# Order of the fading factor's difference and the slots' exponential in a graph softmax kernel

**Trace summary.** One profiled execution on the slowest core, in us unless ns is written; L12 is line 12 of the kernel. 1 busy time (PEld: TensorE's weight loads), 2 busy tenths in 40 slices (PEclk: granted clock), 3 DMA queues, 4 the chain that ended last, 5 costly groups with the idle time before them and its releaser, 6 DMA issues.

```text
span 2618.5 us, 37987 instructions
## 1 busy us (share of the span) xinstructions
PE 1880.0 (72%) x5814; PEld 706.3 (27%) x5815; DVE 1989.2 (76%) x3269; ACT 1458.7 (56%) x4999; POOL 1289.6 (49%) x1520
## 2 busy tenths in 40 slices
PE   2445676577982577787887777877888877888855
PEld 1111111132341133233333333333333333333322
DVE  5678999752011588888888888888898898988866
ACT  5124444210001576676777767777776776776643
POOL 2200000425556566656666657666666665666650
PEclk9789989788975699999999989999998998998877
DMA  2000000000001000000000000000000000000000
GB/s 31 17 23 4 0 0 0 2 10 17 11 13 15 9 10 10 9 10 9 10 9 10 9 10 9 10 9 10 9 10 9 10 10 9 9 10 9 9 5 7
DMA packets 85243, 25.74 MB, mean 10 GB/s; under 512 B 61677, under 2 KB 82271, under 8 KB 85087
## 3 DMA queue, kind: packets, MB, share of 16 engines
q0 software_dynamic: 36672, 18.09, 5.7%
q1 hardware_dynamic: 48463, 6.91, 1.8%
q10 hardware_dynamic: 80, 0.43, 0.1%
HBM read 22.73 MB, written 2.51 MB: 10 GB/s over the span
## 4 chain that ended last, share of the span: by engine, by line
issue 29%; DVE 25%; PE 23%; DVEq 17%; ACT 3%; POOL 1%; another core or an unknown queue 1%; DMA 1%; ACTq 0%; POOLq 0%; PEldq 0%; PEld 0%
PE pair L820 9%; DVE eo L1471 6%; DVE hot L1197 4%; DVEq L1490 4%; PE pw L711 3%; DVE eo L1514 2%; DVE eo L1505 2%; PE pw L807 2%; PE pw L708 2%; PE pw L707 2%; DVE top L1486 2%; ACT eo L1021 2%; DVE top L1491 2%; DVE bank L1499 2%; DVEq L1503 1%
## 5 line engine op out<-in xcount | busy, mean ns | idle before, releaser
L626 POOL DMA_INDIRECT nbr<-table,rec x928 | 961.0, 1036 | 527.3 <-ACT eo L1021 274.0
L820 PE MATMUL pair<-eo,ident 128*128 128x512 f32 x1856 | 890.0, 625 | 12.4 <-issue 7.7
L1021 ACT ACTIVATE eo<-pw,nbr 128x32 f32<-128x32 f32 x3712 | 694.3, 371 | 83.1 <-issue 66.9
L1471 DVE TENSOR_TENSOR eo<-pw,nbr 128x1024 f32 (+1 forms) x348 | 412.5, 1218 | 169.3 <-PE pw L807 94.4
L820 PEld LDWEIGHTS pair<-eo,ident 128*128 128x128 f32 x1856 | 366.2, 201 | 494.9 <-issue 479.6
L807 PE MATMUL pw<-wk,termsT 100*128 100x512 bf16 x928 | 307.5, 417 | 249.8 <-issue 173.8
L1197 DVE TENSOR_SCALAR hot<-iota_key,near_key 128x500 bf16<-128x500 f16 x974 | 273.8, 346 | 59.3 <-issue 31.9
L1010 ACT ACTIVATE eo<-eo 128x2048 f32<-128x2048 f32 x116 | 221.5, 1910 | 107.4 <-DVE eo L1505 85.1
L1514 DVE TENSOR_TENSOR eo<-eo x232 | 272.7, 1216 | 5.9 <-issue 4.0
L1505 DVE TENSOR_TENSOR eo<-eo,bank (+1 forms) x116 | 265.3, 2287 | 10.7
L672 PE MATMUL bank<-hot 128*128 128x500 bf16 x488 | 146.7, 414 | 145.4 <-DVE hot L1197 93.1
(11 more groups left out here) (245 smaller groups left out, 1815.6 us busy)
## 6 DMA issues: line engine op xcount, KB each, us to landing
nbr<-table,rec POOLq DMA_INDIRECT x928
rec<-unit_recs SPq DMA_DIRECT2D x116, 8.0 KB
attr<-in_edge_attr_dram,rec POOLq DMA_INDIRECT x116
unit_recs<-place SPq DMA_DIRECT2D x27, 64.0 KB
shared<-key_row SPq DMA_DIRECT2D x1, 1600.0 KB, 6.7
counts<-in_dst_dram SPq DMA_DIRECT2D x1, 448.0 KB
counts<-in_src_dram SPq DMA_DIRECT2D x1, 448.0 KB
place<-in_src_dram,at_i POOLq DMA_INDIRECT x26, 2.6
```

Source lines behind the costliest of these rows:

```text
L626: pool.indirect_dma_start(nbr[:, b, j * FEAT:(j + 1) * FEAT], None, table, bass.IndirectOffsetOnAxis(ap=rec[:, b, j:j + 1], axis=0)).then_ ...
L820: mm = pe.matmul(total, ident[:], eo[:, ring, j * 2 * CH:(j + 1) * 2 * CH], start=False, stop=(j == SLOT - 1), skip_group_check=True)
L1021: done = act.activation(eo[:, ring, lo:lo + wide], pw[:, j - 4, c * wide:(c + 1) * wide], ACT.Copy, scale=nbr[:, held, j * FEAT + c:j * FE ...
L1471: dve.tensor_tensor(eo[:, bass.ds(ring, 1), k * 4 * CH:(k + 1) * 4 * CH] .rearrange("p r (c f) -> p (r c) f", f=2 * FEAT), pw[:, 2 * (k % ...
```

**Timings so far.**

| | before |
|---|---|
| time, median of 3 | 2403.3 us (2400.13 to 2404.92) |
| profiled execution, span | 2618.5 us |
| VectorE (DVE) busy | 1989.2 us, 76% |
| TensorE (PE) busy | 1880.0 us, 72% |
| ScalarE (ACT) busy | 1458.7 us, 56% |
| GpSimd (POOL) busy | 1289.6 us, 49% |
| mean granted TensorE clock | 0.897 |

**Task.**

```python
w_m = (efeat @ W_msg + b_msg).reshape(E, in_f, -1)
w_a = (efeat @ W_attn + b_attn).reshape(E, in_f, -1)
h_src = feat[src][:, :, None]
e1 = w_m * h_src
e2 = w_a * h_src
seg_max = jax.ops.segment_max(e2, dst, num_segments=N)
ex = jnp.exp(e2 - seg_max[dst])
denom = jax.ops.segment_sum(ex, dst, num_segments=N)
attn = ex / denom[dst]
ft = jax.ops.segment_sum(e1 * attn, dst, num_segments=N)
return ft.sum(axis=1)
```

**Change tried.** In `peaks` VectorE subtracts the new maximum from the slots first and takes the difference for the fading factor behind it. In its unit ScalarE waits for the subtraction and takes the slots' exponential first, and makes the fading factor after it. Nothing is added or taken away.

```diff
@@ -1047,8 +1047,8 @@
                 if ahead > 2:
                     middle(b % 2, u + LEAD)
                 if ahead > 0:
+                    powers((b + 1) % RING, u + 1)
                     fading(u + 1)
-                    powers((b + 1) % RING, u + 1)
                 if ahead > 3:
                     for half in range(2):
                         turned(b % 2, half, u + LEAD)
@@ -1498,12 +1498,12 @@
                 dve.drain()
                 dve.scalar_tensor_tensor(out=after, in0=before, scalar=pen[:, bass.ds(first, 1)], in1=top1[:],
                                          op0=ALU.add, op1=ALU.max)
-                dve.scalar_tensor_tensor(out=mdiff[:], in0=before, scalar=pen[:, bass.ds(first, 1)], in1=top1[:],
-                                         op0=ALU.add, op1=ALU.subtract).then_inc(s_md, 1)
                 dve.drain()
                 here = attention(ring).rearrange("p (s c) o -> p s c o", s=SLOT)
                 dve.tensor_tensor(here, here, wide(after).unsqueeze(1).broadcast_to([P, SLOT, FEAT, FEAT]),
                                   ALU.subtract).then_inc(s_d, 1)
+                dve.scalar_tensor_tensor(out=mdiff[:], in0=before, scalar=pen[:, bass.ds(first, 1)], in1=top1[:],
+                                         op0=ALU.add, op1=ALU.subtract).then_inc(s_md, 1)
```

**Outcome.** Slower: a run takes 0.73% more time than it did.

| | before | after |
|---|---|---|
| time, median | 2401.7 us (2391.4 to 2404.9) | 2413.3 us (2412.6 to 2416.1) |
| ratio | | 1.0073, 95% interval 1.0055 to 1.0092 |
| profiled execution, span | 2400.8 us (a second profile, see below) | 2411.2 us |

The two medians lie 11.6 us, or 0.48%, apart; the ratio, which comes from the recorded comparison of runs and is not the quotient of these medians, says 0.73%. So the kernel became slower by some 12 to 18 us, and all four of its times (2412.6 us and more) lie above all four of before (2404.9 us and less).

The account below looks back on a forecast made before the run. The prediction took units to be bound by VectorE, with ScalarE and TensorE close behind. Of a possible 20 us from delayed copies it counted about a third, 6 us slower, giving 2409 us, between 2393 and 2425.

Parts of the forecast that it names:

- Nothing is won by an earlier exponential: Exponential about 0.4 us sooner, but VectorE's first weighting product, with 0.0 us idle before it in 210 cases, never waited.
- The first copy 0.45 us later: Two fading passes, some 0.9 us together, move behind ScalarE's exponential; less 0.4 us, its copies start about 0.45 us later.
- The factor still a microsecond ahead of its reader: The fading factor, though made later on ScalarE, was still to come a microsecond ahead of its reader.
- About 44 copies without slack, a third of the delay passing on, 6 us: Of 210 ScalarE copies about 44 had no idle time: 44 x 0.45 = 20 us, about a third counted, 6 us slower.
- The direction: Slower, chance 0.42, against faster 0.29 and within 0.2% 0.29.
- VectorE absorbs the rest: In many units without copy slack VectorE is the one behind and absorbs ScalarE's delay, so about a third was counted.
- The way to the other side: Difference's issue hides behind VectorE's subtraction, saving 0.1 us in 105 units: about 2393 us, not slower (faster 0.29, within 0.2% 0.29).

Follow-up runs that it names:

- a second profile: The kernel before, profiled again with no edit, for a trace to lay beside the changed kernel's: span 2400.8 us.
- ScalarE's half alone: Against the kernel before, only ScalarE's order changed: exponential first, fading factor behind it; VectorE still takes the difference ahead of the subtraction. 2442.7 us, ratio 1.0164.

**Why the prediction was right in direction and range, and where it missed.**

**The main cause.** The change takes the fading factor's two passes on ScalarE, 0.8 us together, out of the time in which ScalarE would only have waited for VectorE's subtraction, and puts them behind the exponential, ahead of its copies of the turned terms (the edge terms that TensorE has turned and that ScalarE copies out of PSUM for the products behind). The subtraction ends 0.4 us sooner, so the first copy starts 0.39 us later (5.58 instead of 5.19 us after the update of the maximum). The part of the kernel that the units fill grew by 18.1 us, from 1530.4 to 1548.5 us, and the time by 12 us between the medians, or by 0.73% (18 us) by the recorded ratio of 1.0073. Four runs show that the place and length of these passes are the cause. With only ScalarE's order changed the copies came 0.79 us late and the kernel took 2442.7 us (1.0164 of the kernel before on the same chip). With only VectorE's order changed they came as late, and it took 2435.9 us (1.0149). With the whole change but the factor made between the two copies it took 2405.3 us (1.0016), and with the whole change but the two passes cut to 16 of 256 columns 2397.5 us (1.0009).

**Nothing is won by an earlier exponential: right.** VectorE's first weighting product, which reads the exponential, had 0.0 us of idle time before it in the profile read before the prediction and again 0.0 us, in 224 cases, with the change. The exponential did start 0.4 us sooner, for nobody.

**The first copy 0.45 us later: right, 0.39 us measured.** The prediction's own terms, 0.9 less 0.4 us, make 0.5 us. The two passes delay the copy by 0.79 us behind the start of the exponential, and the exponential starts 0.40 us sooner. The Trainium skill, "Perfetto Trace Analysis", section "Tensor Engine Instruction (MATMUL, LD_WEIGHTS)", notes that ScalarE and VectorE work strictly first in, first out. The trace agrees: in one unit of the changed kernel TensorE's turned terms were there at 1877.36 us, and the copy stood behind the factor until 1877.76 us.

**The factor still a microsecond ahead of its reader: right.** With the change it ended 1.31 us ahead of the accumulation (median; never less than 1.08 us), and VectorE started its weighting product behind the accumulation as soon as before, 0.60 us later.

**About 44 copies without slack, a third of the delay passing on, 6 us: this step failed.** The count was far off, the share nearly right. The 210 copies were two for each of 105 units, and the second ones had idle time before them in every unit, so the 44 stand for 41 of 105 first copies; three more copies had waited, for something other than the two waits that were counted. In an execution of 2400.8 us 106 of 112 first copies had no idle time before them, so nearly every unit is delayed, 45 us in all (0.39 us in 115 spacings). Of this 18.1 us reached the end, two fifths, not far from the third that was a guess (a third of the prediction's 20 us would be nearly 7 us, not 6). The count came from a profile of an execution of 2618.5 us; its page showed the 9% between its span and the timed runs, and I took its counts all the same. That the point of 2409 us lies only 4 us under the measured 2413.3 is flattering: it was a rise of 6 us where the kernel rose by 12 to 18 us, from a starting time 1.6 us above the median of before. The direction was the likeliest of three at 0.42, no more.

**VectorE absorbs the rest: right, and how it passes on is seen in part.** VectorE needs 12.70 us for an ordinary unit and 15.12 us where a tile ends. Before the change the units from 850 to 2350 us stood 11.3 us above that floor in all, with it 29.1 us. In ordinary units the way on is: later copies, a later start and end of ScalarE's scaling of the last two slots, TensorE's product behind it, the second half of its sums, the product for VectorE's third scaling. VectorE waited for that product 18.4 us instead of 5.2 us. When that scaling alone was made 0.45 us shorter, with the first copy still late, those units lost only 0.2 us instead of 13.1 us. The units around the stretches in which TensorE ran at half clock kept their loss (20.2 us, with the change 16.0 us, before 8.3 us), and the whole kernel took 2408.8 us (1.0054, an interval that overlaps that of the change). In that run more of the stretches at half clock were long, over 5 us: 15, with the change 10, before 7. Why is open.

**The way to the other side, a difference hidden behind the subtraction for 0.1 us a unit: it did not show.** From the update of the maximum to the preparation of the terms VectorE took 3.18 us before and 3.17 us after.

**A lower mean clock of TensorE isn't the cause, but half clock has a share in where the time is lost.** From 850 to 2350 us the mean granted clock was 0.97 before and 0.96 after, and with ScalarE's half alone, the slowest kernel, 0.97. Over the whole timed executions it was 0.925 to 0.929 with the change and 0.911 to 0.927 in 13 executions of the kernel before. But of the 17.8 us by which the units moved away from VectorE's floor, 7.7 us lie in units around the stretches at half clock.

**Open.** The part ahead of the units was between 829 and 840 us long in the seven profiles taken after the prediction (first difference at 828.9 to 840.4 us), though no edit touched it, except one that sets a constant ahead of the units. I can't say why, nor why the execution of 2618.5 us was so long.

**What to carry to other kernels.**

Work that an engine does while it waits for another is free only there: 0.8 us moved from inside a wait to behind it cost 0.39 us a unit on that engine, with 0.4 us already taken off because the operation it made way for started sooner. Ask first who waits for the operation that is to come sooner, and then what stands in the queue behind the one that is pushed back. And compare the span of a profile with the timed runs before counting slack in it: in an execution that was 9% long 41 of 105 first copies had no slack, in one of the usual length 106 of 112.

**What the runs showed of the hardware.**

TensorE fell to half clock around the ends of tiles in all seven profiles taken after the prediction; nearly all of these stretches began 8 to 12 us after VectorE's reciprocal, the first operation of a tile's end. With the last two slots' scaling made 0.45 us shorter TensorE had been busy for 0.99 of 3 us before one of them; the two turning and product groups behind took 0.64 and 1.91 us where the same at full clock took 0.40 and 1.05 us. Shorter work ahead of TensorE did not help in these stretches: 14 of the units near them were 1.25 to 1.43 us above VectorE's floor, while before two units were more than 0.9 us above it.

A ScalarE pass of 16 columns took 0.20 to 0.21 us and one of 256 columns 0.40 to 0.42 us, so sixteen times the columns cost twice the time.

An instruction of VectorE can start late though what it reads was there long before: with the factor made between the two copies, where it ended 0.60 us ahead of the accumulation that reads it, the weighting product behind the accumulation started 0.77 us after it at the ends of tiles instead of 0.60 us.
